# A two-layer graph network kernel: three row blocks taken back by VectorE, the fourth stage's left values seeded, one root for two row blocks, and two seeds moved ahead

## The chip, the cores and the metric

The kernel runs as one launch on the eight NeuronCores of one Trainium2 chip. Each core works alone on two of the sixteen graphs. The metric is device time in microseconds (us) of the slowest core. The engines of a core are PE (TensorE: matmul), DVE (VectorE), ACT (ScalarE), POOL (GpSimd) and SP (SyncE, which here issues DMAs). They run their own instruction lists in order and wait for one another on semaphores.

## The reference, cut to what matters

There are 16 graphs of 512 nodes with 384 features. A first network with two layers runs on each, then a second network with one layer; both add their result to `x`.

```python
h = relu(layernorm(x))
for l in range(2):                            # first network
    u_left  = h @ (h @ W_left[l].T).T / sqrt(384)
    u_right = h @ (h @ W_right[l].T).T / sqrt(384)
    u = u_left * (triu(adj)) + u_right * triu(adj, 1).T
    w = exp(u) * adj
    ctx = (w / w.sum(2)) @ (h @ W_lin[l].T + b_lin[l])
    h = relu((ctx - mean) / (std + 1e-3) * ln_a[l] + ln_b[l])
x = x + h
h = relu(layernorm(x))                        # second network
p = softmax(h @ h.T / sqrt(384)) * adj
attn = p / p.sum(2)
ctx = upper(attn) @ (h @ W_left.T + b_left) + diag(attn) * (h @ W_self.T + b_self) \
    + lower(attn) @ (h @ W_right.T + b_right)
x = x + relu(layernorm(ctx) * gamma + beta)
```

## The kernel before, in words

A graph's 512 nodes are four row blocks of 128; its 384 features are three blocks of 128. Each fp32 matmul is made of three matmuls of fp32r halves: every operand is kept as a high part, rounded by ACT on its way out of PSUM, and a low part, the difference, made by DVE (from PSUM) or by POOL (from SBUF). `mm3` (L720) issues the three products.

The work goes in six stages `s`. Stages 0 to 3 are the first network: layer `s // 2` of graph `s % 2`. Stages 4 and 5 are the second network for the first and the second graph. In a stage PE makes the mixed keys `ml` and `mr`, the scores against them, the values (`hl`; in stages 4 and 5 also `hr` and `hs`), the turned features `t` of the next stage, and the context `c` of the stage before. All of these but the scores go through a ring of four PSUM banks, whose order is written out in `ring_jobs` (L53). A job may start on a bank when the job four places ahead of it has been read: `wait_bank` (L731) for PE, `seed` (L511) for ACT. A seed is a copy of the bias row into the bank, on which PE then adds up without clearing it; it stands for the bias that otherwise an operation behind PE adds.

The order of every engine is written out by hand in the five engine functions; there is no scheduler. The places that the change touches:

- **Fourth stage** (`s == 3`; POOL L431, ACT L632, DVE L1462). Here the first graph's second-layer context (`q == 2`) becomes rows: ACT scales them (`context_rows`, L570), DVE takes their moments (`edge_rows`, L1172) and the inverse deviation (`edge_scale`, L1190, whose chain of small steps has the Newton root `rsqrt`, L1108). Row blocks 0 and 1 are normalised on DVE by `centre` (L1199) and `affine` (L1204). Row blocks 2 and 3, named in `SHARED` (L104), are normalised on ACT (`shared_norms`, L581), scaled and shifted on POOL (`scale_and_shift`, L420), and only added to `x` on DVE (`add_rows`, L1209, inside `residual`, L1215). Between these steps DVE makes the low parts of `mr` (L1331), for which PE waits, and the mask of the scores.
- **Left values of the fourth stage** (`hl`, `s == 3`). PE fills the bank, DVE adds the bias into `pt` (`values_bias`, L1357), ACT rounds the high part out of `pt` (L506), POOL makes the low part (`values_lo`, L397). Context 3 waits for the last low part.
- **Fifth stage** (`q == 3`, DVE L1524). The second graph's rows go the same way; only row block 3 is shared with ACT and POOL. At the end stand the moments, the root and `pre_norm` (L1156), whose rows PE transposes (`transposes(5)`).
- **End of the sixth stage**. For each row block PE makes `hr`, `hs` and the context (L978 on); the context's last three matmuls wait for the low part of that block's `hr`, made by DVE. On DVE `soft_block` (L1284) runs per row block: the row sum (`soft_row`, L1247), the moments, the root on one column (`rsqrt_column`, L1120), `affine`, `add_rows`, and SP sends the block out. The first graph's last eight row operations (`first_graph_rows`) and the low part of the next block's `hr` are put between the root's steps; `LOW_STEPS` (L46) says after which step the low part comes.
- **First seeds of the sixth stage** (ACT L705). `hr` 0 and `hs` 0 are seeded behind the high parts of weights 2 and 3.

```python
            for b in range(NB):
                for step, _ in enumerate(soft_block(b)):

                    next(first_rows, None)
                    if b < NB - 1 and step == LOW_STEPS[b]:
                        values_lo(5, "hr", hr_lo[1], hr_hi[1], [b + 1])
```

## Time and profile before

| what | before |
|---|---|
| median of 3 runs | 263.72 us (263.43 to 263.77) |
| profiled execution, its own time | 263.9 us |
| its span, first to last instruction, slowest core | 262.2 us |
| spans of the eight cores | 261.5 to 262.2 us |
| PE busy | 245.7 us, 94% of the span |
| DVE busy | 170.8 us, 65% |
| ACT busy | 112.8 us, 43% |
| POOL busy | 113.0 us, 43% |
| mean granted clock of PE, per core | 0.986 to 0.992 |

The profile is of the slowest core. Times in it count from the start of its span; 1.7 us of the execution lie around the span. An operation's line in the profile is the line of the kernel that issues it, or of a helper. In a timeline row the first number is the start, the second the length; the brackets give how long the engine had been idle before, and which operation on which engine released it. DVE and PE work in a pipeline, so the next instruction may start before the length of the one before is over, and starts are what is counted below.

### The profile page before, as it was taken

To read this page: it belongs to the slowest core of one execution; us is meant where nothing else is said; L and a number is where in the kernel's file an instruction comes from. 1 tells how busy PE (TensorE), PEld (TensorE's weight loads), DVE (VectorE), ACT (ScalarE), POOL (GpSimd) and SP (SyncE) were. 2 spreads that over 40 slices of the span, in tenths; PEclk is the share of its full clock that TensorE was granted. 3 is DMA by queue.
4 is the path that set the end of the run, shared out by engine and by line. 5 is a ranking of instruction groups with operands and counts; after the bars stand their busy time and mean duration, and the time that the engine had idled before them with its cause. 6 is when DMAs were issued, how large, how long until landed. Compare 5 with 4: busy or idle time off the path is not lost.

```text
span 262.2 us, 4905 instructions; the slowest of 8 cores (261.5 to 262.2 us)
## 1 busy us (share of the span) xinstructions
PE 245.7 (94%) x1422; PEld 232.4 (89%) x1422; DVE 170.8 (65%) x515; ACT 112.8 (43%) x210; POOL 113.0 (43%) x127
## 2 busy tenths in 40 slices
PE   5999999999999999999999999899999999899860
PEld 5898899889999889999898999899989999799750
DVE  1644774344757233759537888937987767879885
ACT  2343325742276422274723117725656654323200
POOL 2179007753069800076540725996309853420000
PEclk9999999999999999999999999999999999999995
DMA  5998007923000300000020000000000000000311
GB/s 127 253 310 292 2 4 207 288 67 119 4 2 0 90 2 0 1 4 0 0 85 9 0 0 2 1 0 2 0 1 5 0 0 2 1 2 19 132 41 49
DMA packets 4729, 13.94 MB, mean 53 GB/s; under 512 B 608, under 2 KB 2656, under 8 KB 4448
## 3 DMA queue, kind: packets, MB, share of 16 engines
q1 hardware_dynamic: 4272, 13.05, 16.2%
q10 hardware_dynamic: 432, 0.59, 0.9%
q8 instruction: 12, 0.20, 0.3%
q14 instruction: 13, 0.11, 0.1%
HBM read 12.06 MB, written 1.57 MB: 52 GB/s over the span
## 4 chain that ended last, share of the span: by engine, by line
PE 70%; DVE 12%; issue 9%; DMA 4%; POOL 2%; ACT 2%; DVEq 1%; SPq 0%; ACTq 0%; POOLq 0%
PE ring L721 12%; PE ring L723 11%; PE ring L722 11%; PE score L722 6%; PE score L723 6%; PE score L721 6%; PE ring L778 3%; PE ring L777 3%; PE ring L781 3%; PE ring L937 3%; DMA td<-in_w 2%; POOL hl_lo L397 2%; DVE stats L1136 2%; DMA xres<-in_x 1%; DVE adjt L1255 1%
## 5 line engine op out<-in xcount | busy, mean ns | idle before, releaser
L409 POOL TENSOR_TENSOR td<-td,adjt 128x512 f32<-128x512 f32 x13 | 16.6, 1291 | 60.5 <-ACT td L539 60.5
L403 POOL TENSOR_TENSOR d_lo<-td,d_hi 128x512 fp32r<-128x512 f32 (+1 forms) x22 | 30.3, 1392 | 13.9 <-ACT d_hi L568 13.9
L721 PE MATMUL ring<-w_hi,ht_hi 128*128 128x384 f32 x93 | 31.6, 339 | 1.5 <-ACT ring L525 1.5
L723 PE MATMUL ring<-w_hi,ht_lo 128*128 128x384 f32 x93 | 31.3, 337 | 0.0
L1331 DVE TENSOR_TENSOR mix<-ring,mix 128x512 fp32r<-128x512 f32 x24 | 15.8, 688 | 23.6 <-ACT mix L499 23.6
L722 PE MATMUL ring<-w_lo,ht_hi 128*128 128x384 f32 x93 | 31.1, 335 | 0.0
L721 PE MATMUL score<-mix,ht_hi 128*128 128x384 f32 (+1 forms) x96 | 29.8, 311 | 0.0
L723 PE MATMUL score<-mix,ht_lo 128*128 128x384 f32 (+1 forms) x96 | 29.6, 308 | 0.0
L722 PE MATMUL score<-mix,ht_hi 128*128 128x384 f32 (+1 forms) x96 | 29.5, 308 | 0.0
L721 PE MATMUL ring<-hl_hi,d_hi 128*128 128x386 f32 x84 | 28.7, 342 | 0.8 <-POOL hl_lo L397 0.8
L723 PE MATMUL ring<-hl_hi,d_lo 128*128 128x386 f32 x84 | 28.6, 340 | 0.0
L722 PE MATMUL ring<-hl_lo,d_hi 128*128 128x386 f32 x84 | 28.5, 339 | 0.0
L390 POOL TENSOR_TENSOR w_lo<-w_stage,w_hi 128x384 fp32r<-128x384 f32 x21 | 21.2, 1040 | 5.8 <-ACT w_hi L485 5.8
L568 ACT ACTIVATE d_hi<-td 128x512 fp32r<-128x512 f32 (+1 forms) x24 | 15.7, 667 | 17.4 <-POOL td L409 9.0
L499 ACT ACTIVATE mix<-ring 128x512 fp32r<-128x512 f32 x24 | 13.5, 599 | 20.0 <-PE ring L723 14.9
L574 ACT ACTIVATE xhat<-ring,small 128x384 f32<-128x384 f32 x16 | 9.3, 581 | 23.7 <-DVE small L1179 23.7
L721 PEld LDWEIGHTS ring<-w_hi,ht_hi 128*128 128x128 f32 x93 | 17.4, 188 | 1.8 <-issue 1.8
L721 PEld LDWEIGHTS score<-mix,ht_hi 128*128 128x128 f32 x96 | 18.1, 188 | 0.3
L722 PEld LDWEIGHTS score<-mix,ht_hi 128*128 128x128 f32 x96 | 18.0, 188 | 0.1
L723 PEld LDWEIGHTS score<-mix,ht_lo 128*128 128x128 f32 x96 | 18.0, 187 | 0.0
L539 ACT ACTIVATE td<-td 128x512 f32<-128x512 f32 x16 | 9.8, 628 | 18.7 <-DVE td L1383 10.9
L722 PEld LDWEIGHTS ring<-w_lo,ht_hi 128*128 128x128 f32 x93 | 17.5, 188 | 0.0
(184 smaller groups left out, 629.6 us busy)
## 6 DMA issues: line engine op xcount, KB each, us to landing
w_stage<-in_w SPq DMA_DIRECT2D x7, 576.0 KB, 4.7
adjt<-in_adjt SPq DMA_DIRECT2D x2, 1024.0 KB, 9.9
adjn<-in_adj SPq DMA_DIRECT2D x2, 640.0 KB, 12.2
vec<-in_vec SPq DMA_DIRECT2D x1, 960.0 KB, 11.9
xres<-in_x SPq DMA_DIRECT2D x2, 384.0 KB, 9.5
out<-xres SPq DMA_DIRECT2D x1, 768.0 KB, 4.1
out<-xres SPq DMA_DIRECT2D x4, 192.0 KB, 1.9
adjt<-in_w SPq DMA_DIRECT2D x1, 576.0 KB, 10.7
```

Of the source, the lines that this page charges most:

```text
L390: pool.tensor_tensor(w_lo[:, n % 3, k, :], stage_of(n)[:, k, :], w_hi[:, n % 3, k, :].bitcast(F32), ALU.subtract).then_inc(w_lo_done, 1)
L403: pool.tensor_tensor(d_lo[:, J, 0:w], td[:, J, 0:w], d_hi[:, J, 0:w].bitcast(F32), ALU.subtract).then_inc(weight_lo, 1)
L409: pool.tensor_tensor(td[:, J, 0:S], td[:, J, 0:S], adjt[s % 2][:, J, :], ALU.mult).then_inc(weight_done, 1)
L499: act.activation(hi[:, k, :], bank(name, s, k)[:, :], ACT.Copy).then_inc(mixed_hi, 1)
L539: act.activation(td[:, J, 0:S], td[:, J, 0:S], ACT.Exp).then_inc(exp_done, 1)
L568: act.activation(d_hi[:, J, 0:w], td[:, J, 0:w], ACT.Copy).then_inc(weight_hi, 1)
L574: act.activation(rows_of[q][:, b, :], bank("c", q, b)[:, 0:H], ACT.Copy, scale=rden[:, b:b + 1]).then_inc(context_read, 1)
L721: pe.matmul(dst, a[0], b[0], start=start, stop=False, skip_group_check=onto_seed)
L722: pe.matmul(dst, a[0], b[1], start=False, stop=False, skip_group_check=onto_seed)
L723: return pe.matmul(dst, a[1], b[0], start=False, stop=stop, skip_group_check=onto_seed)
L777: pe.matmul(bank(name, s, c)[:, :], w[0], high, start=k == 0, stop=False)
L1331: dve.tensor_tensor(lo[:, k, :], bank(name, s, k)[:, :], hi[:, k, :].bitcast(F32), ALU.subtract).then_inc(mixed_lo, 1)
```

## The change

1. `SHARED` goes. All row blocks of `q == 2` and `q == 3` are centred, scaled, shifted and added on DVE; ACT's three `context_norm` and POOL's six operations on them go. DVE no longer makes `ctx_nb` for them.
2. `hl` of the fourth stage is seeded: ACT copies the bias row into the bank, PE adds up on it, ACT rounds the high part straight out of the bank, and DVE makes the low part from the bank, in the place where it added the bias. POOL's four low parts go. ACT's four high parts come before and after the first exponential of the stage instead of after the weights.
3. At the end of the sixth stage row block 0 stops after `centre`; row block 1 takes both variances and one root over two columns (`rsqrt`, eight steps), then shifts and adds both blocks. `LOW_STEPS` goes from (3, 5, 5) to (2, 2, 3).
4. ACT's seeds of `hr` 0 and `hs` 0 of the sixth stage come behind the high parts of weights 1 and 2 instead of 2 and 3.

PE's list of instructions is the same; only what it waits for differs. No DMA is added or taken out.

```diff
-LOW_STEPS = (3, 5, 5)
+LOW_STEPS = (2, 2, 3)
...
-SEEDS = ([("hr", 4, k) for k in range(NB)] + [("hs", 4, k) for k in range(NB)] +
+SEEDS = ([("hl", 3, k) for k in range(NB)] + [("hr", 4, k) for k in range(NB)] + [("hs", 4, k) for k in range(NB)] +
          [("hr", 5, 0), ("hs", 5, 0), ("hr", 5, 1), ("hs", 5, 1), ("hr", 5, 2), ("hs", 5, 2), ("hr", 5, 3), ("hs", 5, 3)])
...
-SHARED = {2: [2, 3], 3: [3]}
...
@@ gpsimd @@
-            def scale_and_shift(q, b):
-
-                block = rows_of[q][:, b, :]
-                pool.wait_ge(normed_act, shared_number(q, b))
-                pool.tensor_tensor(block, block, vec[:, V_LN_A, :], ALU.mult).then_inc(scaled, 1)
-                pool.wait_ge(scaled, shared_number(q, b))
-                pool.tensor_tensor(block, block, vec[:, V_LN_B, :], ALU.add).then_inc(shifted, 1)
...
-                    for b in SHARED[2]:
-                        scale_and_shift(2, b)
...
-                if s > 0:
+                if 0 < s < 3:
                     values_lo(s, "hl", hl_hi[x], hl_lo[x])
...
-            for b in SHARED[3]:
-                scale_and_shift(3, b)
...
@@ scalar @@
-                bias = V_RIGHT if name == "hr" else V_SELF
+                bias = {"hl": V_LIN + 1, "hr": V_RIGHT, "hs": V_SELF}[name]
...
                     context_rows(2)
+                    seed("hl", 3, 0)
                     mixed_hi_of(s, "mr")
-                    shared_norms(2)
+                    for k in range(1, NB):
+                        seed("hl", 3, k)
+                    values_hi(3, "hl", hl_hi[1], [0])
                     exp_of(s, 0)
+                    values_hi(3, "hl", hl_hi[1], range(1, NB))
                     pre_norm(4, xhat)
                     exp_of(s, 1)
...
                     weight_hi_of(s, 0)
                     weight_hi_of(s, 1)
-                    values_hi(s, "hl", hl_hi[x])
                     continue
...
-            shared_norms(3)
...
                 weight_hi_of(5, J)
-                if J > 1:
-                    seed(("hr", "hs")[J - 2], 5, 0)
+                if J in (1, 2):
+                    seed(("hr", "hs")[J - 1], 5, 0)
...
@@ tensor @@
-                    if name in ("hr", "hs"):
+                    if (name, s, b) in SEEDS:
                         pe.wait_ge(seeded, SEEDS.index((name, s, b)) + 1)
...
-                                k == 0 and s < 4, k == NC - 1, name in ("hr", "hs"))
+                                k == 0 and s < 3, k == NC - 1, (name, s, b) in SEEDS)
...
@@ vector @@
-                dve.scalar_tensor_tensor(ctx_nb, mean, -1.0, ctx_rs, ALU.mult, ALU.mult).then_inc(context_scaled, 1)
+                if not own_rows:
+                    dve.scalar_tensor_tensor(ctx_nb, mean, -1.0, ctx_rs, ALU.mult, ALU.mult).then_inc(context_scaled, 1)
...
             def residual(q):
...
-                own = [b for b in range(NB) if b not in SHARED[q]]
                 last = None
                 for b in range(NB + 2):
-                    if b in own:
+                    if b < NB:
                         normed[b] = mark(affine(q, b))
-                    if b - 1 in own:
+                    if 0 < b <= NB:
                         dve.wait_ge(dve_chain, normed[b - 1])
-                    elif b - 1 in SHARED[q]:
-                        dve.wait_ge(shifted, shared_number(q, b - 1))
-                    if 0 < b <= NB:
                         added[b - 1] = mark(add_rows(q, b - 1))
...
             def soft_block(b):
 
-                c = slice(b, b + 1)
                 yield from soft_row(5, b)
+                if b == 0:
+                    centre(5, b)
+                    return
+                bs = (0, 1) if b == 1 else (b,)
+                c = slice(bs[0], b + 1)
                 variance = mark(soft_variance(c))
                 centred = centre(5, b)
                 dve.wait_ge(dve_chain, variance)
-                yield from rsqrt_column(ctx_rs[:, c], c)
+                yield from rsqrt(ctx_rs[:, c], c) if b == 1 else rsqrt_column(ctx_rs[:, c], c)
                 dve.wait_ge(dve_chain, centred)
-                yield from steps(affine(5, b))
-                add_rows(5, b).then_inc(out_ready[1], 1)
+                shifted = [mark(affine(5, j)) for j in bs]
+                yield
+                for j, done in zip(bs, shifted):
+                    dve.wait_ge(dve_chain, done)
+                    add_rows(5, j).then_inc(out_ready[1], 1)
...
-                    scaling = edge_scale()
-                    for b in range(NB // 2):
+                    scaling = edge_scale(own_rows=True)
+                    for b in range(NB):
                         next(scaling)
                         centre(2, b)
-                    next(scaling)
                     mixed_lo_of(s, "mr", [0])
...
-                        values_bias(s, "hl", V_LIN + s // 2, [b])
+                        values_lo(s, "hl", hl_lo[1], hl_hi[1], [b])
...
-                    values_bias(s, "hl", V_LIN + s // 2, [NB - 1])
+                    values_lo(s, "hl", hl_lo[1], hl_hi[1], [NB - 1])
...
-            scaling = edge_scale()
-            for b in range(NB - 1):
+            scaling = edge_scale(own_rows=True)
+            for b in range(NB):
                 next(scaling)
                 centre(3, b)
```

Three places show the order. In the order rows the names are those of the tiles, with the buffer's number behind them; line numbers differ between the two kernels.

DVE, fourth stage, from the first centred row block to the third low part of `mr` (`mix<-ring`); in the kernel before, `L1201` is `centre`, `L1206` `affine`, `L1212` `add_rows`:

```order
L1201 SCALAR_TENSOR_TENSOR xhat<-xhat,moments,vec 128x384
L1111 TENSOR_SCALAR small<-small 128x4
L1201 SCALAR_TENSOR_TENSOR xhat<-xhat,moments,vec 128x384
L1112 TENSOR_TENSOR small<-small 128x4
L1331 TENSOR_TENSOR mix<-ring1,mix 128x512
L1113 TENSOR_TENSOR small<-small 128x4
L1114 SCALAR_TENSOR_TENSOR small<-small 128x4
L1331 TENSOR_TENSOR mix<-ring2,mix 128x512
```

In the changed kernel, where `L1175` is `centre` and `L1308` the low part:

```order
L1175 SCALAR_TENSOR_TENSOR xhat<-xhat,moments,vec 128x384
L1084 TENSOR_SCALAR small<-small 128x4
L1175 SCALAR_TENSOR_TENSOR xhat<-xhat,moments,vec 128x384
L1085 TENSOR_TENSOR small<-small 128x4
L1175 SCALAR_TENSOR_TENSOR xhat<-xhat,moments,vec 128x384
L1086 TENSOR_TENSOR small<-small 128x4
L1175 SCALAR_TENSOR_TENSOR xhat<-xhat,moments,vec 128x384
L1308 TENSOR_TENSOR mix<-ring1,mix 128x512
L1087 SCALAR_TENSOR_TENSOR small<-small 128x4
L1088 SCALAR_TENSOR_TENSOR small<-small 128x4
L1308 TENSOR_TENSOR mix<-ring2,mix 128x512
```

Two more row blocks are centred ahead of the first low part of `mr`, and one more step of the root lies ahead of it.

ACT, sixth stage, the first seeds (`ring<-vec`) among the high parts of the weights (`d_hi<-td`), before:

```order
L568 ACTIVATE d_hi<-td 128x640 [waits weight_done,ring_full] x3
L525 ACTIVATE ring2<-vec 128x384 [waits soft_read]
L568 ACTIVATE d_hi<-td 128x640 [waits weight_done,ring_full]
L525 ACTIVATE ring3<-vec 128x384 [waits soft_read]
L509 ACTIVATE ht_hi0<-ring2 128x384 [waits ring_full]
```

and in the changed kernel:

```order
L545 ACTIVATE d_hi<-td 128x640 [waits weight_done,ring_full] x2
L502 ACTIVATE ring2<-vec 128x384 [waits soft_read]
L545 ACTIVATE d_hi<-td 128x640 [waits weight_done,ring_full]
L502 ACTIVATE ring3<-vec 128x384 [waits soft_read]
L545 ACTIVATE d_hi<-td 128x640 [waits weight_done,ring_full]
L484 ACTIVATE ht_hi0<-ring2 128x384 [waits ring_full]
```

The seed of `hs` 0 (`ring3`) no longer stands behind the fourth weight's high part.

DVE, the end of the sixth stage, row block 1 from its moments on, before (`adjt0` holds the rows, `ht_lo0` the low part of `hr`, `xres1` the output; `L1276` is the variance, `L1201` `centre`, `L1123` to `L1132` the root):

```order
L1141 BN_AGGR moments<-stats 128x2
L1276 SCALAR_TENSOR_TENSOR small<-moments,small 128x1
L1201 SCALAR_TENSOR_TENSOR adjt0<-adjt0,moments,vec 128x384
L1123 TENSOR_SCALAR small<-small 128x1
L1124 TENSOR_SCALAR small<-small 128x1
L1127 TENSOR_SCALAR small<-small 128x1
L1128 SCALAR_TENSOR_TENSOR small<-small 128x1
L1338 TENSOR_TENSOR ht_lo0<-ring0,ht_hi0 128x384
```

and in the changed kernel, where `xres0` is the first graph's output and `L1084` on the root of two columns:

```order
L1186 SCALAR_TENSOR_TENSOR xres0<-xhat,xres0 128x384
L1114 BN_AGGR moments<-stats 128x2
L1186 SCALAR_TENSOR_TENSOR xres0<-xhat,xres0 128x384
L1315 TENSOR_TENSOR ht_lo0<-ring0,ht_hi0 128x384
L1246 SCALAR_TENSOR_TENSOR small<-moments,small 128x2
L1175 SCALAR_TENSOR_TENSOR adjt0<-adjt0,moments,vec 128x384
L1084 TENSOR_SCALAR small<-small 128x2
L1186 SCALAR_TENSOR_TENSOR xres0<-xhat,xres0 128x384
L1085 TENSOR_TENSOR small<-small 128x2
L1186 SCALAR_TENSOR_TENSOR xres0<-xhat,xres0 128x384
L1086 TENSOR_TENSOR small<-small 128x2
```

The low part of `hr` 2 moves from among the root's steps to ahead of the variance, the root is on two columns, and the first graph's four additions, which lay in row block 0, now lie in row block 1.

## Rows read from the trace of the kernel before


**Rows 1.** Timeline of PE (start us, us, engine, line, operation [idle before <-releaser]): its waits

```profile
168.41 0.34 PE L723 MATMUL ring<-w_hi,ht_lo 128*128 128x384 f32 x1
...
169.49 0.41 PE L721 MATMUL ring<-hl_hi,d_hi 128*128 128x386 f32 x1 [0.74 <-POOL hl_lo L397]
...
195.17 0.34 PE L723 MATMUL ring<-w_hi,ht_lo 128*128 128x384 f32 x1
...
195.96 1.55 PE L937 MATMUL ring<-ident,xhat 128*128 128x128 f32 x12 [0.46 <-DVE xhat L1159]
...
197.27 0.42 PE L721 MATMUL ring<-w_hi,ht_hi 128*128 128x384 f32 x1
...
229.66 0.41 PE L721 MATMUL ring<-w_hi,ht_hi 128*128 128x384 f32 x1 [1.49 <-ACT ring L525]
...
246.37 0.41 PE L721 MATMUL ring<-ht_hi,d_hi 128*128 128x386 f32 x1 [1.23 <-DVE ht_lo L1338]
```

**Rows 2.** Windows: stretch, length and PE busy, granted clock as share of 2.4 GHz, DMA

```profile
226.00:230.00 4.00, 2.51 (x15) 1.00 0.01 2
```

**Rows 3.** Timeline of DVE, fourth stage

```profile
139.56 0.62 DVE L1201 SCALAR_TENSOR_TENSOR xhat<-xhat,moments,vec 128x384 f32<-128x384 f32 x1
...
140.09 0.17 DVE L1111 TENSOR_SCALAR small<-small 128x4 int32<-128x4 int32 x1
...
142.19 0.69 DVE L1331 TENSOR_TENSOR mix<-ring,mix 128x512 fp32r<-128x512 f32 x1 [0.39 <-ACT mix L499]
...
146.29 0.69 DVE L1331 TENSOR_TENSOR mix<-ring,mix 128x512 fp32r<-128x512 f32 x1
```

**Rows 4.** Timeline of PE, fourth stage, where the third right block is first used

```profile
147.16 0.31 PE L721 MATMUL score<-mix,ht_hi 128*128 128x256 f32 x1
```

**Rows 5.** Timeline of DVE, fifth stage, second graph's rows

```profile
186.75 1.38 DVE L1206 SCALAR_TENSOR_TENSOR xhat<-xhat,small,vec 128x384 f32<-128x384 f32 x1
...
188.04 1.37 DVE L1212 SCALAR_TENSOR_TENSOR xres<-xhat,xres 128x384 f32<-128x384 f32 x1
...
189.80 0.53 DVE L1212 SCALAR_TENSOR_TENSOR xres<-xhat,xres 128x384 f32<-128x384 f32 x1
...
190.26 0.55 DVE L1136 BATCH_NORM_STATS2 stats<-xres 128x6 f32<-128x384 f32 x1
...
195.23 1.25 DVE L1159 TENSOR_SCALAR xhat<-xres,moments,small 128x384 f32<-128x384 f32 x3
```

**Rows 6.** Timeline of POOL, fifth stage

```profile
186.25 1.45 POOL L424 TENSOR_TENSOR xhat<-xhat,vec 128x384 f32<-128x384 f32 x1 [4.62 <-ACT xhat L578]
```

**Rows 7.** Timeline of ACT, three seeds

```profile
196.58 0.49 ACT L525 ACTIVATE ring<-vec 128x384 f32<-128x384 f32 x1
...
225.63 0.48 ACT L525 ACTIVATE ring<-vec 128x384 f32<-128x384 f32 x1
...
229.04 0.47 ACT L525 ACTIVATE ring<-vec 128x384 f32<-128x384 f32 x1
```

**Rows 8.** Timeline of PE, last matmul of contexts 0 and 1 of the sixth stage

```profile
233.79 0.34 PE L723 MATMUL ring<-ht_hi,d_lo 128*128 128x386 f32 x1
...
239.57 0.34 PE L723 MATMUL ring<-ht_hi,d_lo 128*128 128x386 f32 x1
```

**Rows 9.** Timeline of DVE, end of the sixth stage

```profile
233.44 0.16 DVE L1117 SCALAR_TENSOR_TENSOR small<-small 128x4 f32<-128x4 f32 x1
...
233.71 0.16 DVE L1118 SCALAR_TENSOR_TENSOR small<-small 128x4 f32<-128x4 f32 x1
...
234.25 0.61 DVE L1255 SCALAR_TENSOR_TENSOR adjt<-adjn,small,ring 128x384 f32<-128x384 f32 x1 [0.38 <-PE ring L723]
...
242.66 0.61 DVE L1255 SCALAR_TENSOR_TENSOR adjt<-adjn,small,ring 128x384 f32<-128x384 f32 x1
...
248.75 0.61 DVE L1255 SCALAR_TENSOR_TENSOR adjt<-adjn,small,ring 128x384 f32<-128x384 f32 x1
...
254.48 0.61 DVE L1255 SCALAR_TENSOR_TENSOR adjt<-adjn,small,ring 128x384 f32<-128x384 f32 x1
```

More of the change, by code:

```diff
@@ L100, in mixed_number @@
     return 6 * s + (NC if name == "mr" else 0) + k
-SHARED = {2: [2, 3], 3: [3]}
-def shared_number(q, b):
-    return [(s, c) for s in SHARED for c in SHARED[s]].index((q, b)) + 1
 def gnn_kernel(nc, x_in, adj_in, adjt_in, w_in, vec_in, lnab_in, out):
@@ L220, in gnn_kernel @@
         context_scaled = sem("context_scaled")
-        normed_act = sem("normed_act")
-        scaled = sem("scaled")
-        shifted = sem("shifted")
         pre_scaled = sem("pre_scaled")
@@ L285, in value_low @@
         def value_low(s, name, k):
-            if s < 4:
+            if s < 3:
                 return value_lo, value_number(s, name, k) + 1
             if (s, name) == (4, "hr"):
-                return value_lo, 16 + k + 1
-            return value_lo_dve, [(4, "hl"), (5, "hl"), (5, "hr")].index((s, name)) * NB + k + 1
+                return value_lo, 12 + k + 1
+            return value_lo_dve, [(3, "hl"), (4, "hl"), (5, "hl"), (5, "hr")].index((s, name)) * NB + k + 1
         def weight_split(s, J):
@@ L503, in values_hi @@
                     n = value_number(s, name, k)
-                    if s < 4:
+                    if s < 3:
                         act.wait_ge(value_biased, n + 1)
@@ L517, in seed @@
                     act.wait_ge(soft_read, count(q - 4, c))
+                elif what == "mr":
+                    act.wait_ge(mixed_lo, mixed_number(q, what, c) + 1)
                 elif (what, q) == ("hr", 4):
@@ L531, in copy_values @@
                 if k == 0:
-                    act.wait_ge(value_lo, 16)
+                    act.wait_ge(value_lo, 12)
                 act.activation(pt[:, n % 4, 0:H], bank("hr", 4, k)[:, 0:H], ACT.Copy).then_inc(values_copied, 1)
@@ L579, in context_norm @@
                                       scale=ctx_rs[:, b:b + 1], bias=ctx_nb[:, b:b + 1])
-            def shared_norms(q):
-                act.wait_ge(context_scaled, q + 1)
-                for b in SHARED[q]:
-                    context_norm(q, b).then_inc(normed_act, 1)
             def self_values(s, bs=range(NB)):
@@ L746, in wait_bank @@
                     pe.wait_ge(mixed_lo, mixed_number(q, what, c) + 1)
-                elif what in ("hl", "hr") and q < 4:
+                elif what in ("hl", "hr") and q < 3:
                     pe.wait_ge(value_biased, value_number(q, what, c) + 1)
@@ L1106, in finish, with rsqrt @@
                     pass
-            def rsqrt(y):
-                u, t, p = uvar, nt, q2
+            def rsqrt(y, c=slice(0, NB)):
+                u, t, p = uvar[:, c], nt[:, c], q2[:, c]
                 yield from steps(dve.tensor_scalar(y.bitcast(I32), u.bitcast(I32), -0.5, RSQRT_GUESS, ALU.mult, ALU.add))
@@ L1188, in edge_rows, with edge_scale @@
                 dve.wait_ge(dve_chain, block_moments(NB - 1, last))
-            def edge_scale():
+            def edge_scale(own_rows=False):
                 yield from steps(dve.tensor_scalar(uvar, var, RSQRT_SCALE * H / (H - 1.0), 1e-30, ALU.mult, ALU.max))
```

## The prediction

> **What bounds the kernel now.** I read the shares of busy time first: PE is busy for 94% of the span, so time goes only where PE waits, or behind PE's end. Then I went through PE's timeline for its waits. Besides the start it has four, all in the second half [rows 1]: at 169.49 for POOL's left low parts, at 195.96 for the rows that DVE normalises, at 229.66 for ACT's seed of `hs` 0, at 246.37 for DVE's low part of `hr` 2. The time that each costs is counted from where PE's next matmul would have started: PE starts one every 0.175 us (33 from 233.79 to 239.57 [rows 8]), so it was ready at 168.59 and lost 0.90, was ready at 195.35 and lost 0.61, was ready at 228.00 (229.66 less the idle 1.49, less the 0.17 by which a matmul's length exceeds its step) and lost 1.66. The windows show the granted clock at 1.00, the 2.4 GHz level, through the longest of these waits [rows 2]; no change of clock is in the sum.
>
> The end belongs to DVE. Its row sums of blocks 1, 2 and 3 start at 242.66, 248.75 and 254.48 without an idle time in front [rows 9], while PE had finished block 1's context by 239.57 [rows 8]. DVE is some 2.6 us behind there, and each block takes it 5.7 to 6.1. So at the end what counts is when DVE may start block 1, and how long blocks 1 and 2 take it.
>
> All times below are in the clock of this profile. Its execution took 263.9 us (span 262.2), 0.18 above the median of 263.72; the sum is a difference and is taken off the median.
>
> **The change part by part.**
>
> *Left values of the fourth stage.* The bias addition on DVE becomes a low part of the same 384 elements, in the same place. Four seeds on ACT, about 0.48 each [rows 7], fall where ACT waits for PE or for DVE. POOL's four low parts go, and with them PE's wait at 169.49: 0.90, and 0.07 because the first matmul after a wait takes a longer step. Gain **0.97**. If the new low parts on DVE were late the gain would be lost, but the last one stands ahead of the next stage's features, some ten us before PE's context 3.
>
> *Rows of the fourth stage, all on DVE.* Two more centrings stand before the low parts of `mr`, 0.53 each from start to start (139.56 to 140.09 [rows 3]), together 1.06. Against that: DVE's wait of 0.39 for the second `mr` disappears, of which 0.29 came on top of the chain; two of the root's waits of some 0.27 (233.44 to 233.71 [rows 9]) now lie under a centring and under a low part, 0.20 each; the step for `ctx_nb` goes, 0.08. Net 0.30 later for the third low part, which then starts at 146.59 instead of 146.29. PE used it at 147.16 [rows 4], 0.18 after it was written, without slack. So here is a new wait: loss **0.35** with the slow restart. Bounds: 0 if PE has a little slack after all, 1.06 if nothing is absorbed. I take the count of the chain. Behind this the two further shifts replace waits for POOL, and the scores' mask comes at the same time as before.
>
> *Rows of the fifth stage.* PE now reaches the second graph's transposes 0.62 earlier, at 194.73, and DVE starts its chain that much sooner. DVE centres and shifts block 3 itself, some 0.8 us of work net. But two of its steps took 1.38 and 1.37 beside POOL's scaling (POOL from 186.25 [rows 6]); the same addition took 0.53, starts 0.46 apart, once POOL was idle [rows 5]. I take the short lengths for both, so 1.6 us go, and the rows that PE needs, at 195.23 before [rows 5], come at about 193.8, ahead of PE. PE's wait goes. What is late next is the seed of the last `hs` of the fifth stage: it stands behind a copy of an earlier `hs`, itself 0.62 sooner, so it ends near 196.1 where PE, done with the transposes at 196.04, wants it: a wait of 0.2. PE, which went on at 197.27 [rows 1], goes on at 196.2. Gain over the two waits **0.44**; from here to 228 PE runs without a wait and its neighbours wait for it, so all that follows comes 1.06 sooner (0.97 - 0.35 + 0.44).
>
> The Trainium skill ("SBUF — State Buffer", Who interferes with whom) says that a VectorE instruction with both inputs in SBUF and a GpSimd instruction that reads SBUF hold each other off for a whole instruction. By that rule the two long rows are POOL's doing and the sum stands as above; were they DVE's own, the early gain would be gone and the sum would give 261.8, which is rival 1.
>
> *First seeds.* The seed of `hs` 0 ran at 229.04, behind the fourth weight's high part; it now goes where that of `hr` 0 was, at 225.63 [rows 7], over two us before PE wants it at 228.00. PE's wait of 1.66 goes.
>
> *End of the sixth stage, PE side.* From the start of `hs` 0 to the last matmul of context 1 PE took 9.91 (229.66 to 239.57 [rows 1, 8]), 0.07 of it the slow restart; from 228.00 that gives 237.84. DVE took up context 0 0.46 after its last matmul (233.79 to 234.25 [rows 8, 9]), so it can start block 1 at **238.30**. The low part of `hr` 1, which PE needs in time for this, moves ahead of block 0's centring and is written near 237.3; PE wants it at 237.5. By then DVE has no work left from block 0 but its centring, and waits 0.5.
>
> *End of the sixth stage, DVE side.* Block 1 before took 6.09 (242.66 to 248.75 [rows 9]). Now it holds thirteen steps on 384 elements: five of the 0.53 kind [rows 3] and eight of the 0.46 kind (189.80 to 190.26 [rows 5]) are 6.33. The root has eight steps; no row shows it on two columns. Its nearest rows are the steps on four, 0.27 apart [rows 9]; six of them with nothing to fill them are 1.62. The short steps under long ones add some 0.55. Together **8.5**, so block 2 starts at 246.8 instead of 248.75, 1.95 sooner; in block 2 the low part moves a little and costs 0.05. Net gain **1.9**. Bounds of the root: at the 0.16 that a step itself lasts 0.7 less, at 0.54 (233.71 to 234.25, a wait for PE included [rows 9]) 1.6 more; I take 0.27, as the steps are the same instructions. Block 3 and its way out are as before. PE will still wait about 0.9 for the low part of `hr` 3, but context 3 is done near 250.8 and DVE comes to it at 252.6, so that costs nothing; its cover is 1.8 us.
>
> At no cost: fewer instructions on POOL and ACT, hidden under PE; no DMA is added, and the outputs of row block 0 and of the first graph go out later but before the last one.
>
> **Sum.** 1.06 before the sixth stage's end and 1.9 in it: 2.95. The median becomes **260.8** (the profiled execution 260.95), 1.1% less.
>
> **The rivals.**
>
> 1. *The early gain does not come.* The two long rows are long by themselves, or the third low part of `mr` is later by all of 1.06. For it: the added work is DVE's, and DVE has no idle time in those chains. Against: the lengths fall back as soon as POOL stops [rows 5, 6]. The 1.06 goes, 1.9 stays: 261.8.
> 2. *The end does not gain.* The pair in block 1 takes 1.9 longer than I count, say because the first graph's additions were a free filling of block 0 and now stand in the way. For it: block 1 grows from 6.09 to 8.5, and it can't start before PE's context. Against: the removed root of block 0 was serial. Then 1.06 is left: 262.7.
> 3. *The seed is no sooner in effect*: PE still waits for `hs` 0, since the seed also waits until DVE has read the fifth stage's context 1. For it: nothing in the rows. DVE then starts block 1 near 240.0, as 239.57 and 0.46 give, and the end gains 0.25: 262.4.
> 4. *Slower.* Place: DVE's start of block 1. Before, DVE had other work while PE came late; now it stands still, and the pair starts at the context, so each us by which PE is late there costs one. The point from which the end is worse: 240.2 (248.75 less 8.5); with the 1.06 from before, 241.3, three us later than I count. A chain could make it so: the seed of `hs` 1 waits for DVE's low part of `hr` 0, PE for the seed, DVE for PE. With the largest wait that rows show there, 1.49, beyond that point: 265.2.
>
> **How the numbers follow.** Forecast 0.66, rival 1 0.12, rival 2 0.09, rival 3 0.03, rivals 1 and 2 together (near 263.7, no change) 0.05, rival 4 0.05. A measurement of this kernel can tell about 0.2%, 0.5 us, from no change. Faster: 0.66 + 0.12 + 0.09 + 0.03 = 0.90; same 0.05; slower 0.05. The forecast's own range is 260.2 (no wait for `mr`, root steps a little shorter) to 261.5 (root steps at 0.4, between the taken value and the upper bound). With rivals 1 and 3 it holds 0.81, so the range runs from 260.2 to 262.5.
>
> **What would show it.** Right: PE's waits at 169, 196 and 229 gone; a new one of 0.3 near 147.4 for the third `mr` low part and one of 0.2 for a seed near 196.1; POOL idle under the fifth stage's rows and no step there over 0.65; block 1's row sum at 237.2, 0.5 after an idle DVE, block 2's at 245.7, block 3's at 251.5; a span near 259.2. Wrong: block 1 not waiting for PE, block 1 to block 2 over 9.3, or PE's context 3 of the first network (169.49 before) no sooner than 169.2.

## The result and the profile after

The changed kernel takes **260.8 us** (median of 4 runs, 260.57 to 261.23); the kernel before stands at 263.72 (4 runs, 263.43 to 263.77). The ratio is 0.9889, 95% interval 0.9877 to 0.9902: 1.1% less, well outside the 0.2% that a measurement can tell from no change. The forecast was 260.8, range 260.2 to 262.5. The changed kernel timed again, beside the last runs below, gave the same ratio (0.9889). Four of the kernels below, late seeds, pair alone, seeds alone, and pair and seeds, had one execution of 288 to 290 us each, with the cores of one die or of both at a lower granted clock; all times and ratios here leave these out.

The profiled execution took 260.77 us, span 259.1. Of its page, busy time, share of the span and count of each engine:

```profile
PE 245.4 (95%) x1422; PEld 233.1 (90%) x1422; DVE 167.4 (65%) x512; ACT 113.6 (44%) x211; POOL 100.2 (39%) x117
```

PE works as long as before, in a span that is 3.1 us shorter. POOL lost 13 us of work and DVE 3.4, although DVE took over POOL's rows. The list of PE's waits (engine, line, for whom: us in total, times, longest) has two entries left:

```profile
PE score L1005 <- POOL hl_lo L373: 3.1, 1, 3.1
PE ring L694 <- DVE ht_lo L1315: 0.7, 1, 0.7
```

The first is the start of the kernel, the second the last context's low part, that of `hr` 3, at the end (forecast: about 0.9, at no cost). The four of [rows 1] are gone. PE's timeline shows what is there now at the places of [rows 4] and of the first three waits of [rows 1]:

```profile
146.75 0.34 PE L696 MATMUL score<-mix,ht_lo 128*128 128x384 f32 x1
147.23 0.36 PE L694 MATMUL score<-mix,ht_hi 128*128 128x256 f32 x1
...
168.38 0.34 PE L696 MATMUL ring<-w_hi,ht_lo 128*128 128x384 f32 x1
168.55 0.34 PE L694 MATMUL ring<-hl_hi,d_hi 128*128 128x386 f32 x1
...
194.16 0.34 PE L696 MATMUL ring<-w_hi,ht_lo 128*128 128x384 f32 x1
194.33 1.47 PE L910 MATMUL ring<-ident,xhat 128*128 128x128 f32 x12
195.81 0.41 PE L694 MATMUL ring<-w_hi,ht_hi 128*128 128x384 f32 x1
...
226.28 0.34 PE L696 MATMUL ring<-w_hi,ht_lo 128*128 128x384 f32 x1
226.46 0.34 PE L694 MATMUL ring<-w_hi,ht_hi 128*128 128x384 f32 x1
```

A step of 0.17 is no wait. From 146.75 to 147.23 it is 0.48: the new wait for the third low part of `mr`, too short to be marked as idle. Context 3 (168.55), the transposes (194.33) and `hs` 0 of the sixth stage (226.46) follow at 0.17 or 0.18. The transposes last 1.48 to the next matmul where they took 1.31 before: the 0.17 is the wait for the last `hs` seed.

DVE's timeline, the second graph's rows [rows 5], and its end [rows 9]:

```profile
185.68 0.61 DVE L1180 SCALAR_TENSOR_TENSOR xhat<-xhat,small,vec 128x384 f32<-128x384 f32 x1
186.21 0.55 DVE L1186 SCALAR_TENSOR_TENSOR xres<-xhat,xres 128x384 f32<-128x384 f32 x1
...
232.16 0.16 DVE L1091 SCALAR_TENSOR_TENSOR small<-small 128x4 f32<-128x4 f32 x1
232.64 0.61 DVE L1225 SCALAR_TENSOR_TENSOR adjt<-adjn,small,ring 128x384 f32<-128x384 f32 x1 [0.32 <-PE ring L696]
...
235.42 0.55 DVE L1315 TENSOR_TENSOR ht_lo<-ring,ht_hi 128x384 fp32r<-128x384 f32 x1
235.89 0.60 DVE L1175 SCALAR_TENSOR_TENSOR adjt<-adjt,moments,vec 128x384 f32<-128x384 f32 x1
236.99 0.62 DVE L1225 SCALAR_TENSOR_TENSOR adjt<-adjn,small,ring 128x384 f32<-128x384 f32 x1 [0.49 <-PE ring L696]
...
242.84 0.16 DVE L1090 SCALAR_TENSOR_TENSOR small<-small 128x2 f32<-128x2 f32 x1
243.10 0.16 DVE L1091 SCALAR_TENSOR_TENSOR small<-small 128x2 f32<-128x2 f32 x1
243.45 1.15 DVE L1180 SCALAR_TENSOR_TENSOR adjt<-adjt,small,vec 128x384 f32<-128x384 f32 x2 [0.18 <-DVE small L1091]
...
245.45 0.61 DVE L1225 SCALAR_TENSOR_TENSOR adjt<-adjn,small,ring 128x384 f32<-128x384 f32 x1
...
251.24 0.61 DVE L1225 SCALAR_TENSOR_TENSOR adjt<-adjn,small,ring 128x384 f32<-128x384 f32 x1
```

No long step is over 0.62. Block 1's row sum starts behind an idle 0.49, block 2's 8.46 later, block 3's 5.79 after that. The root's steps on two columns start 0.26 apart, as on four.

The two profiles are of different cores, and a core's clock starts where its own first instruction is; so the table counts from one mark, the first centring of the fourth stage (139.56 before [rows 3], 139.33 after), and compares with what the prediction's terms add up to at each place:

| us after the first centring | before | after | moved | forecast |
|---|---|---|---|---|
| PE context 3 | 29.93 | 29.22 | -0.71 | -0.55 |
| PE transposes of the second graph | 56.40 | 55.00 | -1.40 | -1.23 |
| PE last `hs` | 57.71 | 56.48 | -1.23 | -1.07 |
| DVE row sum of block 1 | 103.10 | 97.66 | -5.44 | -5.42 |
| DVE row sum of block 2 | 109.19 | 106.12 | -3.07 | -3.01 |
| DVE row sum of block 3 | 114.92 | 111.91 | -3.01 | -2.96 |
| DVE last addition | 119.86 | 116.85 | -3.01 | -2.96 |

### The profile page after: what moved, and what is told of

Read it like the earlier page. It is cut to its first block, busy times and chain, and to the rows that moved or that the text cites. A ratio compares the mean times of both kernels' runs of the same rounds, so it can differ in the third digit from the quotient of the medians.

```text
span 259.1 us, 4873 instructions; the slowest of 8 cores (257.6 to 259.1 us)
## 1 busy us (share of the span) xinstructions
PE 245.4 (95%) x1422; PEld 233.1 (90%) x1422; DVE 167.4 (65%) x512; ACT 113.6 (44%) x211; POOL 100.2 (39%) x117
## 4 chain that ended last, share of the span: by engine, by line
PE 87%; DVE 6%; issue 4%; POOL 1%; DVEq 0%; ACT 0%; POOLq 0%; ACTq 0%
PE ring L694 15%; PE ring L696 15%; PE ring L695 14%; PE score L694 6%; PE score L695 6%; PE score L696 6%; PE score L1005 3%; PE ring L751 3%; PE ring L750 3%; PE ring L754 3%; PE ring L910 3%; PE score L999 1%; PE ring L838 1%; PE ring L825 1%; PE ring L844 1%
## 5 line engine op out<-in xcount | busy, mean ns | idle before, releaser
L1308 DVE TENSOR_TENSOR mix<-ring,mix 128x512 fp32r<-128x512 f32 x24 | 15.8, 688 | 23.2 <-ACT mix L474 23.2
L696 PEld LDWEIGHTS ring<-w_hi,ht_lo 128*128 128x128 f32 x93 | 17.5, 188 | 0.0
```

The costliest lines, as they stand in the source:

```text
L696: return pe.matmul(dst, a[1], b[0], start=False, stop=stop, skip_group_check=onto_seed)
L1308: dve.tensor_tensor(lo[:, k, :], bank(name, s, k)[:, :], hi[:, k, :].bitcast(F32), ALU.subtract).then_inc(mixed_lo, 1)
```

## The experiments

Two questions were open. Do the seed and the common root pay each for itself, or only together, as the prediction's sum implies without saying it? And are the three early terms (low part, left values, rows) of the size and the cause that the prediction gave? All kernels were timed beside the kernel before, which gave 263.8 to 263.9 there; ratios are to it, with 95% intervals. The last column is DVE's last addition in the profile, counted from the mark of the table above. It leaves out what differs from core to core ahead of the mark, and the eight cores of a run agree in it within 0.15 us, so it tells smaller differences than the time does (before 119.86, changed 116.85).

| run | us | ratio to before | last addition |
|---|---|---|---|
| late seeds (changed kernel) | 262.36 | 0.9945 [0.9932, 0.9959] | 118.26 |
| own roots (changed kernel) | 262.73 | 0.9957 [0.9945, 0.9970] | 118.47 |
| pair alone (kernel before) | 263.76 | 0.9997 [0.9988, 1.0006] | 119.63 |
| seeds alone (kernel before) | 263.87 | 1.0002 [0.9993, 1.0011] | 119.77 |
| pair and seeds (kernel before) | 262.04 | 0.9930 [0.9917, 0.9944] | 118.18 |
| last row block shared | 261.28 | 0.9911 [0.9894, 0.9927] | 117.39 |
| left values unseeded | 261.54 | 0.9915 [0.9900, 0.9929] | 117.59 |
| third low part sooner | 260.57 | 0.9878 [0.9863, 0.9893] | 116.47 |
| and a shift in the gap | 260.30 | 0.9866 [0.9851, 0.9881] | 116.12 |
| and the tails as filling | 258.97 | 0.9813 [0.9800, 0.9826] | 114.91 |
| changed kernel again | 260.98 | 0.9889 [0.9874, 0.9904] | 116.85 |

The changed kernel again, as a control:

> The changed kernel itself, as a control on the same chip as the two runs beside it: 260.8 to 260.9, and between the version with the tails as filling and this one 1.8 by theory A, 0.5 to 0.8 by the rival.

### The end of the sixth stage: four combinations

**Late seeds.** The changed kernel, the first seeds put back:

```diff
-                if J in (1, 2):
-                    seed(("hr", "hs")[J - 1], 5, 0)
+                if J > 1:
+                    seed(("hr", "hs")[J - 2], 5, 0)
```

> The changed kernel with one part undone: the first two seeds of the sixth stage stand behind the third and fourth weights again. Theory A (the seed and the pair pay only together, about 0.25 each alone, 1.9 both): PE waits 1.66 for hs 0 again, context 1 and with it DVE's start of block 1 come 1.66 later (from 236.99 to 238.65), everything behind it too: 262.4. Rival B (PE's wait for the seed was the whole cost at the end): 262.4 too. Rival C (DVE's root of block 0 was the whole cost, the seed adds little): 261.0.

**Own roots.** The changed kernel with `soft_block` as before the change and its low parts in the old places:

```diff
-LOW_STEPS = (2, 2, 3)
+LOW_STEPS = (3, 5, 5)
...
-                if b == 0:
-                    centre(5, b)
-                    return
-                bs = (0, 1) if b == 1 else (b,)
-                c = slice(bs[0], b + 1)
...
-                yield from rsqrt(ctx_rs[:, c], c) if b == 1 else rsqrt_column(ctx_rs[:, c], c)
+                yield from rsqrt_column(ctx_rs[:, c], c)
...
```

> The changed kernel with one part undone: each of the last four row blocks takes its own root again, and the low parts stand at the old places (steps 3, 5, 5). Theory A: DVE takes up block 0 where it does now (232.6), block 0 takes 8.41 and block 1 6.09 as before the change, so block 2 starts at 247.1 instead of 245.45; with 0.05 back in block 2: 262.4. Rival B: 260.8 to 261.0. Rival C: 262.4 as well, but then the kernel before with the pair alone has to give the same 1.6.

**Pair alone** and **seeds alone.** The kernel before with one of the two parts; the edits are the two diffs above, turned round:

> The kernel before with the common root of blocks 0 and 1 alone (and its low-part places), seeds and all else as before. Theory A: PE's context 1 still ends near 239.57 on account of the late seed, block 1 starts at 240.03 behind an idle time of some 2 us and takes 8.5, block 2 starts near 248.5 instead of 248.75: 0.2 gained, 263.5. Rival B: 263.7. Rival C: 1.6 to 1.9 gained, 262.0.

> The kernel before with the sooner seeds alone. Theory A: PE's wait of 1.66 before hs 0 goes, but DVE's root for the first graph ends at 233.87 and DVE is busy from there to the end, so block 0 starts near 233.98 instead of 234.25: 0.27 gained, 263.45. Rival B: 1.66 gained, 262.05. Rival C: 263.7.

**Pair and seeds.** The kernel before with both, and nothing else of the change:

> The kernel before with the common root and the sooner seeds together, stages four and five as before. Alone the two gave +0.04 and +0.07. Theory A (each is hidden behind the other: late seeds hold PE's context 1, the old block 0 holds DVE): together they give 1.8 to 1.9, 261.95; PE's waits near 169 and 196 stay. Rival (the parts add up): 263.9.

Measured, by the ratios: undone in the changed kernel, the seeds cost 1.5 and the roots 1.8 (from the mark 1.4 and 1.6); alone on the kernel before, neither gives anything that a time can tell (from the mark 0.2 for the pair, 0.1 for the seeds); together they give 1.8 (1.7). So the parts do not add up. Rivals B and C fall, and so does the simple sum. Why, the traces say. With the pair alone, DVE reaches block 1 early and stands still for it, since PE's context 1 is held back by the late seed (DVE's timeline):

```profile
237.79 0.60 DVE L1201 SCALAR_TENSOR_TENSOR adjt<-adjt,moments,vec 128x384 f32<-128x384 f32 x1
240.30 0.61 DVE L1255 SCALAR_TENSOR_TENSOR adjt<-adjn,small,ring 128x384 f32<-128x384 f32 x1 [1.91 <-PE ring L723]
```

Late seeds in the changed kernel show the same idle 1.91 in front of block 1. With the seeds alone, PE is done with context 0 long before DVE comes (PE's last matmul of it, then DVE's last two steps of the first graph's root and block 0):

```profile
232.13 0.34 PE L723 MATMUL ring<-ht_hi,d_lo 128*128 128x386 f32 x1
```

```profile
233.52 0.16 DVE L1117 SCALAR_TENSOR_TENSOR small<-small 128x4 f32<-128x4 f32 x1
233.79 0.16 DVE L1118 SCALAR_TENSOR_TENSOR small<-small 128x4 f32<-128x4 f32 x1
234.27 0.62 DVE L1255 SCALAR_TENSOR_TENSOR adjt<-adjn,small,ring 128x384 f32<-128x384 f32 x1 [0.32 <-PE ring L723]
```

Block 0 starts at 234.27, where 233.98 was expected, and that is where the expectation read a row wrongly. The row says "idle 0.32, released by PE", but PE's matmul started 2.14 earlier. Block 0 follows the root's last step by 0.48 here; it is 0.48 in the changed kernel too (232.16 to 232.64), and was 0.54 before [rows 9], where PE was late as well. Four waits stand in DVE's list in front of that row sum (the root, the sums, the copy of `hs`, the context), and the bracket names one of them. So of the wait in [rows 9] only 0.06 was PE's, and the seeds alone had 0.06 to give, not 0.27.

**What follows:** PE was late by the seed and DVE by the chain of block 0. Each hid the other, and only both together move block 1.

### The early terms

**Last row block shared.** The changed kernel with ACT and POOL normalising block 3 of the fifth stage again:

```diff
+SHARED = {2: [], 3: [3]}
...
-            scaling = edge_scale(own_rows=True)
-            for b in range(NB):
+            scaling = edge_scale()
+            for b in range(NB - 1):
                 next(scaling)
                 centre(3, b)
```

> The changed kernel with one part undone: the last row block of the fifth stage goes over ScalarE and GpSimd again (stage four stays all on DVE). Theory A (GpSimd's scaling lengthens DVE's long steps beside it, and the rows come too late for PE): two or more of DVE's steps in that stage take 1.2 to 1.4 again instead of 0.55 to 0.61, the rows that PE transposes come 0.6 to 1 later, PE waits about 0.45 more before the second graph's transposes: 261.25. Rival 1 of the prediction (the long steps are DVE's own): they stay at 0.55 to 0.61 and the time at 260.8.

The time is 261.28, as theory A has it, and its mechanism is there. DVE's two steps, and POOL's two beside them:

```profile
185.48 1.38 DVE L1208 SCALAR_TENSOR_TENSOR xhat<-xhat,small,vec 128x384 f32<-128x384 f32 x1
186.78 1.36 DVE L1214 SCALAR_TENSOR_TENSOR xres<-xhat,xres 128x384 f32<-128x384 f32 x1
```

```profile
184.99 1.46 POOL L423 TENSOR_TENSOR xhat<-xhat,vec 128x384 f32<-128x384 f32 x1 [5.49 <-ACT xhat L576]
186.59 1.15 POOL L425 TENSOR_TENSOR xhat<-xhat,vec 128x384 f32<-128x384 f32 x1
```

The same two steps take 0.61 and 0.55 when POOL is idle, so rival 1 of the prediction falls. But the agreement of the time is partly luck. PE steps to the transposes in 0.45 instead of 0.17; the last `hs` comes 0.11 later (counted from the mark), since its seed is less late then, and two us on PE is 0.19 behind. Another 0.35 arises on DVE, much later, in front of the aggregation of the first network's third soft block:

```profile
225.74 0.18 DVE L1142 BATCH_NORM_AGGREGATE moments<-stats 128x2 f32<-128x6 f32 x1 [0.46 <-DVE stats L1137]
```

It starts 1.02 behind its statistics; the three others like it, and all four in the profile of every other kernel here, start 0.66 or 0.67 behind. All 8 cores are 0.5 late at block 0 in this kernel. The row itself is not the reason. The trace holds more of DVE's list than its busy instructions, the waits above all; counted over all of it, the delayed aggregation is entry 828 here. In the other kernels that entry passes under a longer instruction. The same delay stands at entry 956, 128 further, in the kernel before, in own roots and in seeds alone, on all cores: in front of block 1's addition. DVE's timeline of the kernel before, the shift and the addition of block 1, then of block 2:

```profile
247.19 0.62 DVE L1206 SCALAR_TENSOR_TENSOR adjt<-adjt,small,vec 128x384 f32<-128x384 f32 x1 [0.18 <-DVE small L1132]
248.28 0.56 DVE L1212 SCALAR_TENSOR_TENSOR xres<-adjt,xres 128x384 f32<-128x384 f32 x1 [0.47 <-DVE adjt L1206]
...
253.28 0.62 DVE L1206 SCALAR_TENSOR_TENSOR adjt<-adjt,small,vec 128x384 f32<-128x384 f32 x1 [0.18 <-DVE small L1132]
254.00 0.56 DVE L1212 SCALAR_TENSOR_TENSOR xres<-adjt,xres 128x384 f32<-128x384 f32 x1
```

The addition follows its shift by 1.09 in block 1 and by 0.72 in block 2, 0.37 less. In the changed kernel entry 956 is a short step of the root under a centring, and nothing is lost. So such a delay belongs to a place in DVE's list, and the length of the list ahead of it decides what it falls on. On all cores of these four kernels an instruction fetch of 8192 bytes begins 0.6 to 0.9 behind the place; that fetching is the cause was not tried and stays open.

So what is shown of the row's return is the 1.38 and 1.36, and some 0.2 on PE; not the expected 0.45. The rows do come 0.76 later than in the changed kernel (54.53 after the mark instead of 53.77), but 0.33 of their lateness before the change was not this row's: two steps on four columns took 0.23 and 0.42 beside POOL's last mask, and take 0.17 and 0.16 in both these kernels, as POOL, free of the left values, is through with the masks by then (with the left values unseeded the 0.42 is back).

**Left values unseeded.** The changed kernel with the fourth stage's bias back on DVE and its low parts on POOL:

```diff
-SEEDS = ([("hl", 3, k) for k in range(NB)] + [("hr", 4, k) for k in range(NB)] + [("hs", 4, k) for k in range(NB)] +
+SEEDS = ([("hr", 4, k) for k in range(NB)] + [("hs", 4, k) for k in range(NB)] +
...
-                if 0 < s < 3:
+                if s > 0:
                     values_lo(s, "hl", hl_hi[x], hl_lo[x])
...
-                        values_lo(s, "hl", hl_lo[1], hl_hi[1], [b])
+                        values_bias(s, "hl", V_LIN + s // 2, [b])
```

> The changed kernel with one part undone: the fourth stage's left values are not seeded; DVE adds their bias and GpSimd writes their low parts, as before the change. Theory A: GpSimd's four low parts (5.0) start behind its weights' low parts at 163.97 and end near 169.0, PE goes on with context 3 at 169.3 to 169.4 instead of 168.55, and all behind it is as much later: 261.6. Rival (the wait would have gone anyway, since GpSimd has no rows to scale any more): 260.8.

261.54 was measured against 261.6 expected, and the wait is where theory A put it (PE's timeline):

```profile
168.49 0.34 PE L692 MATMUL ring<-w_hi,ht_lo 128*128 128x384 f32 x1
169.24 0.42 PE L690 MATMUL ring<-hl_hi,d_hi 128*128 128x386 f32 x1 [0.41 <-POOL hl_lo L385]
```

It costs 0.58 over the usual step of 0.17, not the 0.90 of [rows 1]: counted from the mark PE is ready for context 3 some 0.2 later than before the change, and POOL is done 0.14 sooner. At the end 0.74 is lost: the 0.58, the slow restart, and 0.12 in block 2, which takes 5.91 instead of 5.79, as a part of the delay at entry 956 shows there.

**Third low part sooner.** The changed kernel with that low part moved into the root's chain:

```diff
                     mixed_lo_of(s, "mr", [1])
+                    for _ in range(4):
+                        next(scaling)
+                    mixed_lo_of(s, "mr", [2])
                     finish(scaling)
                     for b, last in enumerate(residual(2)):
-                        if b == 1:
-                            mixed_lo_of(s, "mr", [2])
```

> The changed kernel with the third low part of the right product (stage four) moved up into the root's chain, where its high part has been written for 0.1 us: it starts near 144.1 instead of 146.40. Theory A (the new wait of 0.31 is that low part and is paid in full at the end): PE's step at 146.75 to 147.23 is 0.17 again, everything behind 0.3 sooner: 260.45. Rival (another operand is late next, or the end takes it back): 260.8.

PE's step is 0.18 again, 147.01 to 147.19 on that core, and context 3 comes 28.83 after the mark instead of 29.22. The time is 260.57; the ratio is 0.0011 under the changed kernel's, 0.3 us, inside the width of the intervals. From the mark the last addition moves by 0.38, as far as context 3 does, so nothing of it is taken back later.

### Two steps further

If DVE alone sets the end from block 1 on, its idle time there is worth filling. **A shift in the gap**, on top of the last kernel:

```diff
                     centre(5, b)
+                    yield
                     return
```

> As the run before, and one more of the first graph's shifts stands behind block 0's centring, in DVE's idle time of 0.49 ahead of block 1. Theory A (DVE alone sets the end from block 1 on): block 1 starts at most 0.1 later and has one long step of 0.53 less, but one more root step of 0.27 without filling: 0.25 sooner than the run before, 260.2. Rival (the order within DVE makes no difference): equal to the run before.

260.30, 0.27 less (from the mark 0.35). **The tails as filling**, on top of that: blocks 1 and 2 no longer run their shifts and additions in one piece, these are handed out between the next block's steps.

```diff
+ROOT_STEPS = (4, 11, 9, 9)
...
+                block = soft_block(b)
+                for step in range(ROOT_STEPS[b]):
+                    next(block)
+                    fill()
...
+                filling.append(block)
```

> As the run with the shift in the gap, and the shifts and additions of blocks 1 and 2 no longer run in one piece behind their root: they are handed out between the steps of the next block, whose context PE has by then. Theory A (from block 1 on the end is DVE's alone, and a good part of its time are the gaps of about 0.2 between short steps that wait for each other): block 2's row sum comes near 243.1 instead of 245.03, block 3's near 248.9 instead of 250.82, the last addition 1.3 sooner: 259.0. Rival (PE's context 3 holds block 3, or the gaps are the engine's time and not to be filled): 260.0 to 260.3.

258.97 was measured for 259.0 expected, 1.3 less than the kernel it is built on (from the mark 1.2), 1.9% under the kernel before and 0.8% under the changed one, which ran beside it (260.98). DVE's timeline, from block 2's row sum to block 3's:

```profile
242.43 0.16 DVE L1093 SCALAR_TENSOR_TENSOR small<-small 128x2 f32<-128x2 f32 x1
242.61 0.61 DVE L1227 SCALAR_TENSOR_TENSOR adjt<-adjn,small,ring 128x384 f32<-128x384 f32 x1
243.14 0.15 DVE L1229 TENSOR_TENSOR small<-small,ring 128x1 f32<-128x1 f32 x1
243.21 0.61 DVE L1182 SCALAR_TENSOR_TENSOR adjt<-adjt,small,vec 128x384 f32<-128x384 f32 x1
243.74 0.55 DVE L1111 BATCH_NORM_STATS2 stats<-adjt 128x6 f32<-128x384 f32 x1
...
248.40 0.16 DVE L1107 SCALAR_TENSOR_TENSOR small<-small 128x1 f32<-128x1 f32 x1
248.58 0.61 DVE L1227 SCALAR_TENSOR_TENSOR adjt<-adjn,small,ring 128x384 f32<-128x384 f32 x1
```

Block 2's row sum follows the root's last step by 0.18, and block 1's shift (243.21) stands where DVE had waited for the row sum. The last wait of PE in the list above is gone too, as the low part of `hr` 3 comes sooner.

## Why the prediction came out

**Left values.** The wait of 0.90 goes, as said, and nothing takes its place at context 3.

**Third low part.** DVE wrote it 7.07 behind the first centring instead of 6.73, 0.34 later (counted 0.30), and PE, without slack as forecast, lost about 0.4 there (0.35). The step that failed is that the loss goes through to context 3. Half of it was taken back eleven us later, at the first graph's transposes, where PE before the change had waited a little for DVE's rows, too little to be marked. PE's timeline before, then after:

```profile
157.48 1.47 PE L937 MATMUL ring<-ident,xhat 128*128 128x128 f32 x12
158.91 0.41 PE L721 MATMUL score<-mix,ht_hi 128*128 128x384 f32 x1
```

```profile
157.66 1.47 PE L910 MATMUL ring<-ident,xhat 128*128 128x128 f32 x12
158.89 0.42 PE L694 MATMUL score<-mix,ht_hi 128*128 128x384 f32 x1
```

They held PE for 1.43 before and for 1.23 after, because the rows (DVE's from 17.08 and 17.12 after the mark) came at the same time and PE 0.4 later. So context 3 moved by 0.90 - 0.39 + 0.20 = 0.71, not by 0.55. Moving the low part up, as the experiment did, gains the 0.39 in full only because DVE's rows come sooner with it (16.74 after the mark).

**Fifth stage's rows.** Cause and size as forecast: 0.69 gained from context 3 to the transposes (0.61, and 0.07 for the slow restart of context 3 that is gone), 0.17 lost to the last seed (0.2). The two long steps of POOL's making are 0.76 of the 1.9 by which the rows come sooner; 0.78 is the earlier start, and the 0.33 on two small steps beside the masks was not foreseen.

**Beside POOL.** The two steps took 1.38 and 1.37 beside POOL before, 0.61 and 0.55 without it, and 1.38 and 1.36 with the row given back. The Trainium skill ("SBUF — State Buffer", Who interferes with whom) says that a VectorE instruction with two SBUF inputs contends with a GpSimd instruction that reads SBUF; the trace agrees. The same section says that a VectorE instruction with at most one SBUF input, outside its two-port modes, does not contend. DVE's low part out of PSUM fits: 0.54 in the kernel before, while POOL worked on `hl_lo` from 164.13 on, 0.56 in the changed kernel with POOL's four operations gone, whereas the two products of `td` ahead of it, with two SBUF inputs, fell from 2.71 to 1.66 (rows of before, then of after, DVE's timeline):

```profile
164.26 2.71 DVE L1408 TENSOR_TENSOR td<-td,adjt 128x512 f32<-128x512 f32 x2 [0.58 <-ACT td L539]
...
166.93 0.54 DVE L1338 TENSOR_TENSOR hl_lo<-ring,hl_hi 128x384 fp32r<-128x384 f32 x1
```

```profile
163.46 1.66 DVE L1385 TENSOR_TENSOR td<-td,adjt 128x512 f32<-128x512 f32 x2
...
165.73 0.56 DVE L1315 TENSOR_TENSOR hl_lo<-ring,hl_hi 128x384 fp32r<-128x384 f32 x1 [0.57 <-ACT hl_hi L484]
```

**First seeds.** PE's wait of 1.66 went. Late seeds bring the idle time of 1.5 back, and block 1 starts 1.41 later: 1.66 less about 0.25, the next point's wait, which the late seed hides. Rival 3 falls.

**End, PE side.** Block 1's start was forecast to 0.02, but that is luck: two misses of about a quarter of a us cancel in it. One is the early gain: PE is ready for `hs` 0 at 87.13 after the mark (226.46), 1.31 sooner than before (228.00, 88.44), not 1.06. The other is the low part of `hr` 1. PE's timeline, context 1:

```profile
235.75 0.34 PE L696 MATMUL ring<-hl_hi,d_lo 128*128 128x386 f32 x1
236.12 0.41 PE L694 MATMUL ring<-ht_hi,d_hi 128*128 128x386 f32 x1
...
236.54 0.33 PE L696 MATMUL ring<-ht_hi,d_lo 128*128 128x386 f32 x1
```

From 235.75 to the start of the last matmul it is 0.79 instead of 0.53: DVE wrote that low part from 235.42 on, for 0.55. The step of the prediction that failed is "The low part of `hr` 1 [...] is written near 237.3; PE wants it at 237.5": it came behind PE's want, not 0.2 ahead. The prediction shows no working for the 237.3. It fits a row sum of block 0 at 233.98, as expected for seeds alone, 0.27 behind the root's last step, and the 3.33 from there to the end of the low part (232.64 to 235.97). But block 0 starts 0.48 behind the root. The other step there held: DVE takes up a context 0.46 after its last matmul, and 0.45 at block 1 (236.54 to 236.99).

**End, DVE side.** Block 1 took 8.46 (8.5), block 2 5.79 (5.73 and 0.05 more), the root's steps are 0.26 apart on two columns (0.27). Rival 2 falls: the end gained 1.84 (block 2 moved by 3.07, the last `hs` by 1.23; counted 1.95). A part of this is luck as well: the 6.09 that the prediction took for block 1's own length holds the 0.37 of the delay at entry 956, block 2's 5.73 does not. The change made the list shorter and so hid the delay, which the prediction did not know of. Own roots have it again, the pair alone and the pair with the seeds have not; so 0.37 of the 1.6 that undoing the roots costs, as much of the 1.7 of both parts together, and more than the whole 0.2 of the pair alone come from the delay and not from the root. Rival 4 did not come, but its mechanism is real: the run with late seeds pays every us by which context 1 is late.

## What to carry to other kernels

When two engines are late at the same place, price the parts of a change together: the worth of one part alone, or of one part undone, tells nothing of the sum (at most 0.1 each alone, 1.8 together here). Before counting an idle time as an engine's fault, look up when that engine really finished; a bracket names one of several waits. Before taking a stretch's length as its work, hold it against the next stretch with the same steps (6.09 and 5.73 here). Where an engine sets the end, look for the gaps between its short dependent steps, and fill them with the long ones that now stand in one piece behind them.

## What was not expected of the hardware

- A chain of short DVE steps runs at 0.26 to 0.27 from start to start on one, two or four columns alike, though a step lasts 0.16; two that do not wait for each other start 0.07 apart (243.14 to 243.21 above). Where a step has more than one wait in front of it the start is later: 0.34 or 0.35 with two (243.10 to 243.45), 0.48 with four (232.16 to 232.64). The trace holds the waits themselves as entries about 0.07 apart, here 232.36, 232.43, 232.49 and 232.56, all ahead of the row sum at 232.64; that each further wait costs this much was not tried by itself.
- The first centring of the fourth stage starts anywhere from 138.02 to 139.33 on the eight cores of one execution, and the last addition follows it by 116.77 to 116.88 on all of them. Two profiles are therefore best compared from a mark inside them.
